# Four chained graph layers on one core: the third layer's aggregation as three products of split parts

## The edit

Third layer: `x` is kept as two fp32r parts, `x2_hi` and `x2_lo`. They are made in the second layer, the high part by ScalarE and the low part by VectorE. Each half unit's `mix` (128x512) is copied to fp32r by ScalarE (`mix_hi`), and GpSimd subtracts to get `mix_lo`. The product becomes hi*hi + lo*hi + hi*lo, three fp32r products per tile, and it comes four halves after the transposes (`LAGP`) instead of two. There are six `mix` buffers instead of four. Exp and scale work on halves of a row. The adjacency rows arrive as quarters in four buffers, instead of as whole rows in two. The transposes of a chunk's first half need only the first halves of the scaled rows. The residual `x` is subtracted as two parts, which is one more VectorE operation per chunk, and so is the sum of the two halves' denominators.

Projections: the normalised rows are read back from DRAM (`x3c`), and k, v, q and skip each get a PSUM bank of their own. Before, v and q shared one.

```diff
+MIX = 6
...
+        spread_to = [turned[1][:, :], pair[0][:, CW:QW], pair[1][:, 0:CW], pair[1][:, CW:QW]]
...
+        x2_lo = sb("x2_lo", [P, N], F32R)
+        x2_hi = sb("x2_hi", [P, N], F32R)
...
-        rows2 = [sb(f"rows2_{i}", [P, N], F32, l2) for i in range(HT)]
+        rows2 = [sb(f"rows2_{k}", [P, QW], F32, l2) for k in range(NQ)]
...
-        mix = [sb(f"mix{k}", [P, 2, HW], F32, l2) for k in range(4)]
+        mix_at = ExitStack()
+        mix = [sb(f"mix{k}", [P, 2, HW], F32, mix_at) for k in range(MIX)]
+        mix_at.close()
+        mix_lo = [sb(f"mix_lo{k}", [P, 2, HW], F32R, l2) for k in range(MIX)]
+        mix_hi = [sb(f"mix_hi{k}", [P, 2, HW], F32R, l2) for k in range(MIX)]
...
+        LAGP = 4
+        NRM = 4
+        RS = 2 * UNITS
+        N_TAU = UNITS * (HC + 2)
...
+            def load_x3c(j):
+                for b in range(2):
+                    sp.wait_ge(x3_saved[b], 16 * (j + 1))
+                wait(sp, x3_turn, j - 1)
+                src = rest_dram[1, 2 * j:2 * j + 2, :, :].rearrange("c p n -> p c n")
+                sp.dma_start(x3c[j % 2][:, :].rearrange("p (c n) -> p c n", c=2), src).then_inc(x3c_in[j % 2], 16)
...
+                ahead, n = tau + NQ - 1, tau - UNITS
+                if NQ <= ahead < UNITS * HC:
+                    sp.wait_ge(sc2_out, ahead - NQ + 1)
+                    load_rows2(ahead)
...
-                pe.wait_ge(mix_done, r + 1)
+            def mix_product(r):
+
+                c, v = divmod(r, RS)
+                o = mix_sums[c % 2][:, 0:HW]
+                if v == 0:
+                    wait(pe, fin2, FIN2 * (c - 1))
+                if c == 0 and v % 4 == 0:
+                    pe.wait_ge(x2_lo_done, v // 2 + 2 if v < 14 else NC)
+                pe.wait_ge(mix_hi_done, r + 1)
                 for m in range(2):
-                    t = 4 * v + 2 * s + m
-                    mm = pe.matmul(mix_sums[b][:, 0:HW], xa[:, t * D:(t + 1) * D], mix[(2 * v + s) % 4][:, m, :],
-                                   start=(t == 0), stop=(t == NT - 1))
+                    t = 2 * v + m
+                    d = slice(t * D, (t + 1) * D)
+                    pe.matmul(o, x2_hi[:, d], mix_hi[r % MIX][:, m, :], start=(t == 0), stop=False)
+                    pe.matmul(o, x2_lo[:, d], mix_hi[r % MIX][:, m, :], start=False, stop=False)
+                pe.wait_ge(mix_lo_done, r + 1)
+                for m in range(2):
+                    t = 2 * v + m
+                    d = slice(t * D, (t + 1) * D)
+                    mm = pe.matmul(o, x2_hi[:, d], mix_lo[r % MIX][:, m, :], start=False, stop=(t == NT - 1))
                 mm.then_inc(mix_mm, 1)
...
+            def unit2(tau):
+                jj, u = divmod(tau, UNITS)
+                for half_ in range(2):
+                    r = 2 * (tau - LAG2) + half_
+                    if EARLY2 <= tau < UNITS * HC:
+                        scores2(jj, jj % 2, u, half_)
+                    if 0 <= r < RS * HC:
+                        turn2_of(r)
+                    if 0 <= r - LAGP < RS * HC:
+                        mix_product(r - LAGP)
...
+            def project_kv(j):
                 pe.wait_ge(x3t_done, j + 1)
                 if j > 0:
-                    pe.wait_ge(pp_dve, PPD * (j - 1) + 1)
-                pe.matmul(turned[1][:, :], wk[:, :], x3t[j % 2][:, :], start=True, stop=True).then_inc(pp_mm, 1)
+                    pe.wait_ge(pp_act, PPA * (j - 1) + 3)
+                columns(j, turned[1], wk)
+                if j > 0:
+                    pe.wait_ge(pp_dve, PPD * (j - 1) + 2)
+                rows(j, sums, wv)
...
+            def exp2_half(jj, i, half_):
                 n = HT * jj + i
-                act.wait_ge(max2, n + 1)
-                act.activation(prob[b][i][:, :], prob[b][i][:, :], ACT.Exp, bias=negmax2[:, i:i + 1],
-                               accum_out=den2[:, i:i + 1]).then_inc(exp2, 1)
-                act.wait_ge(exp2, n + 1)
-                act.wait_ge(nrm_chain, 3 * (n + 1))
-                act.activation(prob[b][i][:, :], prob[b][i][:, :], ACT.Copy,
+                m = slice(half_ * N // 2, (half_ + 1) * N // 2)
+                if half_ == 0:
+                    act.wait_ge(max2, n + 1)
+                act.activation(prob[jj % 2][i][:, m], prob[jj % 2][i][:, m], ACT.Exp, bias=negmax2[:, i:i + 1],
+                               accum_out=den2[:, i, half_:half_ + 1]).then_inc(exp2, 1)
...
+            def mix_high(r):
+                act.wait_ge(mix_done, r + 1)
+                wait(act, mix_mm, r - MIX + 1)
+                act.copy(mix_hi[r % MIX][:, :, :], mix[r % MIX][:, :, :]).then_inc(mix_hi_done, 1)
...
+            def unit2(tau):
+                jj, u = divmod(tau, UNITS)
+                r = 2 * (tau - LAG2)
+                if 0 <= r - 1 < RS * HC:
+                    mix_high(r - 1)
+                if u == 0 and 0 <= jj - 1 < HC:
+                    exp2_half(jj - 1, 1, 0)
+                if u in (1, 2) and 0 <= jj - 1 < HC:
+                    scale2_half(jj - 1, 1, u - 1)
+                if u == 4 and jj < HC:
+                    exp2_half(jj, 0, 0)
+                if u in (5, 6) and jj < HC:
+                    scale2_half(jj, 0, u - 5)
+                if 0 <= r < RS * HC:
+                    mix_high(r)
+                if u == 0 and 0 <= jj - 1 < HC:
+                    exp2_half(jj - 1, 1, 1)
+                if u == 4 and jj < HC:
+                    exp2_half(jj, 0, 1)
+                if u == 5 and jj >= 2:
+                    agg2_evict(jj - 2)
...
+            def mix_low(r):
+                pool.wait_ge(mix_hi_done, r + 1)
+                pool.tensor_tensor(mix_lo[r % MIX][:, :, :], mix[r % MIX][:, :, :], mix_hi[r % MIX][:, :, :].bitcast(F32),
+                                   ALU.subtract).then_inc(mix_lo_done, 1)
...
+                dve.wait_ge(rows2_in[k], 16 * (HT * jj + i + 1))
                 wait(dve, turn2, 2 * UNITS * (jj - 2) + 4 * k + 4)
                 m = slice(k * QW, (k + 1) * QW)
-                dve.tensor_tensor_reduce(prob[b][i][:, m], pair[k % 2][:, :], rows2[i][:, m], beta2, -3.0e38,
+                dve.tensor_tensor_reduce(prob[b][i][:, m], pair[k % 2][:, :], rows2[k][:, :], beta2, -3.0e38,
...
+            def x2_low(j):
+                dve.wait_ge(x2_hi_done, j + 1)
+                dve.wait_ge(xn_done, CT * (j + 1))
+                m = slice(CW * j, CW * j + CW)
+                dve.tensor_tensor(x2_lo[:, m], xa[:, m], x2_hi[:, m].bitcast(F32), ALU.subtract).then_inc(x2_lo_done, 1)
...
-            def mix_tiles(r, slot, v, s, c):
+            def mix_tiles(r):
+                c, v = divmod(r, RS)
+                k = v // 2
                 dve.wait_ge(turn2, r + 1)
-                dve.wait_ge(cols2_in[v % 4], 16 * (UNITS // 4 * c + v // 4 + 1))
-                wait(dve, mix_mm, r - 3)
+                dve.wait_ge(cols2_in[k % 4], 16 * (UNITS // 4 * c + k // 4 + 1))
+                wait(dve, mix_mm, r - MIX + 1)
                 for m in range(2):
-                    t = 4 * v + 2 * s + m
-                    ins = dve.scalar_tensor_tensor(mix[(2 * v + s) % 4][:, m, :], cols2[v % 4][:, 2 * s + m, :],
-                                                   dis[:, t:t + 1], turned[slot][:, m * HW:(m + 1) * HW],
+                    t = 2 * v + m
+                    ins = dve.scalar_tensor_tensor(mix[r % MIX][:, m, :], cols2[k % 4][:, t % 4, :],
+                                                   dis[:, t:t + 1], turned[r % 2][:, m * HW:(m + 1) * HW],
                                                    ALU.mult, ALU.add)
                 ins.then_inc(mix_done, 1)
...
+            def finish2(c):
+                o, m = mix_sums[c % 2], slice(HW * c, HW * c + HW)
+                fin.round(c)
+                dve.wait_ge(nat2, c + 1)
+                for i2 in range(HT):
+                    fin.add(dve.tensor_scalar(lin2[:, i2 * P:(i2 + 1) * P], o[:, i2 * P:(i2 + 1) * P],
+                                              dis[:, HT * c + i2:HT * c + i2 + 1], None, ALU.mult))
+                fin.sync()
+                fin.link(dve.scalar_tensor_tensor(lin2[:, :], x2_lo[:, m].bitcast(F32), negsig2, lin2[:, :], ALU.mult, ALU.add))
+                fin.link(dve.scalar_tensor_tensor(res2[:, :], x2_hi[:, m].bitcast(F32), negsig2, lin2[:, :], ALU.mult, ALU.add))
...
+            for tau in range(N_TAU):
+                jj, u = divmod(tau, UNITS)
+                r = 2 * (tau - LAG2)
+                if 0 <= r < RS * HC:
+                    mix_tiles(r)
+                if u == 1 and 0 <= jj - 1 < HC:
+                    norm2(jj - 1, 1)
+                if u == 5 and jj < HC:
+                    norm2(jj, 0)
+                if EARLY2 <= tau < UNITS * HC:
+                    quarter2(jj, jj % 2, u)
+                if tau == 6:
+                    x2_low(NC - 2)
+                    x2_low(NC - 1)
+                if 0 <= r < RS * HC:
+                    mix_tiles(r + 1)
```

(191 more changed lines are left out.)

218 lines of the change are left out of this document (61 added, 157 removed).

## The computation

```python
def _L2(t, x, adj, alpha, beta):                 # the third of four layers
    deg = jnp.clip(adj.sum(axis=1), 1.0)
    dis = deg ** (-0.5)
    adj_norm = dis[:, None] * adj * dis[None, :]
    diffusion = adj_norm @ x - x
    norms = jnp.maximum(jnp.linalg.norm(x, axis=-1), 1e-8)
    sim = x @ x.T / (norms[:, None] * norms[None, :])
    attn = jax.nn.softmax(beta * sim * adj, axis=1)
    return diffusion + jax.nn.sigmoid(alpha) * (attn @ x - x)

x = _layernorm(x + _L0(x, adj))                  # x is (4096, 128), adj is (4096, 4096)
x = _layernorm(x + _L1(x, adj))
x = _layernorm(x + _L2(x, adj))
x = _layernorm(x + _L3(x, adj))                  # four heads, q, k, v and skip projections
```

## The kernel as it stood

| | us |
|---|---|
| time, median of 3 runs | 2044.4 (2043.44 to 2045.3) |
| time of the profiled execution | 2045.29 |
| span of its profile | 2043.5 |
| PE busy in the span | 1990.2 (97%) |
| DVE busy | 1749.6 (86%) |
| ACT busy | 1334.1 (65%) |
| POOL busy | 698.6 (34%) |

### Its profile

How to read it: one execution, slowest core, us unless ns; L and a number is a source line. 1 busy time by engine, 2 the same in 40 slices (tenths; PEclk the granted TensorE clock), 3 DMA queues, 4 the chain that set the end, 5 groups by cost and what they waited for, 6 DMA issues and landing times.

```text
span 2043.5 us, 37443 instructions
## 1 busy us (share of the span) xinstructions
PE 1990.2 (97%) x14080; PEld 1513.2 (74%) x14080; DVE 1749.6 (86%) x3583; ACT 1334.1 (65%) x1643; POOL 698.6 (34%) x384
## 2 busy tenths in 40 slices
PE   8999989988999999999999999999999999999997
PEld 3444577867888888888767777777777777777775
DVE  5998889976888888887688999999999999999996
ACT  0000168755454544443379999999999999999996
POOL 1331242330000000000463455555555464545421
PEclk9999999998999999999999999999999999999999
DMA  9888889957777777776542222232322332322300
GB/s 365 317 298 298 303 314 344 357 220 278 260 266 271 276 263 260 261 269 198 168 145 72 90 79 71 97 99 64 101 69 78 99 90 73 93 76 79 98 13 6
DMA packets 104737, 366.69 MB, mean 179 GB/s; under 512 B 9201, under 2 KB 31217, under 8 KB 100465
## 3 DMA queue, kind: packets, MB, share of 16 engines
q1 hardware_dynamic: 103792, 362.20, 51.2%
q0 software_dynamic: 768, 2.10, 0.3%
HBM read 353.78 MB, written 10.49 MB: 178 GB/s over the span
## 4 chain that ended last, share of the span: by engine, by line
PE 87%; DVE 7%; POOL 3%; ACT 2%; issue 1%; DMA 0%; SPq 0%; ACTq 0%; DVEq 0%; POOLq 0%
PE turned L803 23%; PE pair L786 12%; PE sums L820 12%; PE pair L611 10%; PE turned L674 5%; PE turned L683 5%; PE sums L683 5%; DVE low L1256 3%; PE pair L576 3%; PE pair L578 3%; PE pair L577 3%; PE sums L829 1%; POOL rstd L1091 1%; POOL var_e L1089 1%; PE pair L768 1%
## 5 line engine op out<-in xcount | busy, mean ns | idle before, releaser
L803 PE MATMUL turned<-ident,score 128*128 128x128 f32 x4096 | 525.8, 275 | 0.7 <-ACT probt L1033 0.4
L1024 ACT ACTIVATE score<-score,negmax 128x2048 f32<-128x2048 f32 x256 | 512.7, 2005 | 16.0 <-DVE negmax L1496 7.2
L803 PEld LDWEIGHTS turned<-ident,score 128*128 128x128 f32 x4096 | 464.7, 142 | 73.5 <-issue 36.5
L1033 ACT COPY probt<-turned 128x512 f32<-128x512 f32 x704 | 372.2, 593 | 75.5 <-PE turned L803 71.0
L1483 DVE CUSTOM_DVE_ANT_0 score<-pair,mask 128x1024 f32<-128x1024 f32 x256 | 306.7, 1218 | 30.1 <-PE pair L786 29.1
L1483 DVE CUSTOM_DVE_ANT_0 score<-pair,xb 128x1024 f32<-128x1024 f32 x256 | 306.9, 1218 | 29.1 <-PE pair L786 29.1
L786 PE MATMUL pair<-keys,qs 128*128 128x512 f32 x1024 | 326.2, 426 | 4.1 <-DVE qmax L1483 3.1
L1089 POOL TENSOR_SCALAR var_e<-mv 128x2 f32<-128x2 f32 (+1 forms) x48 | 40.2, 837 | 810.8 <-DVE mv L1425 461.5
L1146 POOL TENSOR_SCALAR mask<-rows 128x1024 bf16<-128x1024 f32 x64 | 232.5, 3633 | 92.9 <-DMA rows<-in_adj_rows 89.3
L1146 POOL TENSOR_SCALAR xb<-rows 128x1024 bf16<-128x1024 f32 x64 | 232.5, 3632 | 72.7 <-DMA rows<-in_adj_rows 69.2
L1380 DVE SCALAR_TENSOR_TENSOR mix<-cols,dis,turned 128x256 f32<-128x256 f32 x512 | 222.1, 476 | 37.8 <-PE turned L674 36.0
(11 more groups left out here) (138 smaller groups left out, 2734.8 us busy)
## 6 DMA issues: line engine op xcount, KB each, us to landing
raw<-in_adj_cols SPq DMA_DIRECT2D x128, 1024.0 KB, 5.0
rows<-in_adj_rows SPq DMA_DIRECT2D x32, 2048.0 KB, 7.6
cols<-in_adj_cols SPq DMA_DIRECT2D x128, 512.0 KB, 4.7
rows<-in_adj_rows SPq DMA_DIRECT2D x128, 512.0 KB, 4.3
qs<-q_dram SPq DMA_DIRECT2D x128, 64.0 KB
q_dram<-q_out SPq DMA_DIRECT2D x8, 512.0 KB, 3.6
rest_in<-rest_dram SPq DMA_DIRECT2D x16, 256.0 KB, 6.1
xa<-in_x SPq DMA_DIRECT2D x4, 512.0 KB, 10.8
```

The source lines that it names most:

```text
L803: mm = pe.transpose(turned[slot][:, m * P:(m + 1) * P], score[s % 2][:, t * P:(t + 1) * P], ident[:, :])
L1024: act.activation(score[s % 2][:, m], score[s % 2][:, m], ACT.Exp, bias=negmax3[:, s % 2:s % 2 + 1], accum_out=den3[:, h, half_, i:i + 1]). ...
L1033: act.copy(probt[:, 4 * q:4 * q + 4, i * P:(i + 1) * P], turned[bank_no[STEPS * jj + s, q] % 3][:, :].rearrange("p (m n) -> p m n", m=4))\
```

## Timing with the edit

Slower: a run takes 1.4% more time than it did.

| | before | changed |
|---|---|---|
| time, median of 4 runs, us | 2044.83 (2043.44 to 2045.3) | 2073.35 (2070.35 to 2076.45) |
| ratio to before | | 1.0142, 95% interval 1.0127 to 1.0157 |
| span of the profile, us | 2043.5 | 2074.7 |
| PE busy, us | 1990.2 | 1970.7 |
| DVE busy, us | 1749.6 | 1816.2 |

A forecast was written before the change was run, and what follows sets the result against it. TensorE sets the pace; after the change three engines lie within 5%. Savings of 31 us in the chunks and 5 us in the projections, less 2 us for the parts of x: 34 us, giving 2010 us, range 1990 to 2042.

The forecast's parts named there:

- VectorE's work per chunk: Third layer: VectorE's 26.7 us per chunk were to become 27.5 us with two more operations.
- A term that was put at nothing: Third layer, from last score to last transpose: the forecast sum held no term for this stretch.
- The strongest way to the other side: GpSimd and VectorE hinder one another streaming from SBUF: half 2.05 us, not 1.98, about 2060 us; slower had chance 0.12.
- TensorE's gain: Third layer: six fp32r products replace four fp32 mix instructions, saving 0.2 us per half; TensorE needs 28.5 us per chunk.
- The old share of 0.85 us: Third layer: the four removed fp32 mix instructions took about 0.21 us each, 0.85 us per half.
- The forecast chunk of 29.5 to 30 us: Third layer: three engines within 5% of each other give this chunk time, about 2 us saved per chunk.
- ScalarE fits in as forecast: Third layer: ScalarE goes from 15.3 to about 27 us per chunk, with halved exps and scales and 16 copies.
- the forecast 31 us: Third layer: about 2 us saved in each of 15.5 full chunks.
- The parts of `x`: Second layer: making them costs ScalarE and VectorE about 10 us, mostly beside TensorE, counted as 2 us.
- The projections: Projections with a PSUM bank per product: some waits go, about 5 us saved.

## Afterwards

### Why the prediction was wrong

The forecast was 2010 us with a range of 1990 to 2042, against 2044 before; 2073 us were measured. The main cause: the subtractions that the change puts on GpSimd make a VectorE instruction with two inputs in SBUF that begins beside one wait until the subtraction ends. With the subtractions taken away, which leaves the low part of `mix` out of the result, the kernel took 2024.3 us. With them kept, and these VectorE instructions rewritten to read at most one tensor from SBUF, it took 2031.3 us. The changed kernel took 2073.4.

**The step that failed: VectorE's work per chunk.** It was put at 26.7 us plus two more operations, 27.5 us, by durations from a kernel in which GpSimd was nearly idle in that layer (3.32 of 50 us). Busy time of the twelve chunks from the first score product of chunk 3 to that of chunk 15, in the kernel before, in the changed one, and in the changed one without the subtractions (us; PE, PEld, DVE, ACT, POOL, PE clock, DMA share, GB/s):

```profile
529.02:913.86 384.84, 384.84 (x2139) 331.20 (x2137) 319.75 (x781) 183.67 (x84) 19.93 (x49) 1.00 0.75 267
```

```profile
531.30:931.49 400.19, 366.27 (x2523) 317.77 (x2522) 365.68 (x817) 295.70 (x348) 266.55 (x242) 1.00 0.78 257
```

```profile
527.70:892.32 364.62, 363.18 (x2523) 318.31 (x2521) 325.97 (x817) 295.67 (x348) 19.94 (x48) 1.00 0.86 281
```

Per chunk DVE is busy 26.6 us before, 30.5 changed and 27.2 without the subtractions. So the added instructions cost little more than half a microsecond, less than the 0.8 us assumed, although there are three of them in a chunk and not two (the sum of the halves' denominators comes twice). The other 3.3 us are waiting. By the groups over the whole layer they are the two norm products, twice per chunk (means 563 and 739 ns instead of 160), `res` (1285 instead of 485) and `lin` (1048 instead of 485): 2 x (0.40 + 0.58) + 0.80 + 0.56 = 3.3 us per chunk. Nearly all of it reached the chunk, which takes 33.3 us and only 30.4 us without the subtractions. A wait as short as 1 us wasn't absorbed: TensorE then idled 1.11 us before its transposes. By the code, the transposes and the scores have two PSUM buffers each (`turned`, `pair`), so TensorE can run only little ahead of VectorE; more buffers were not tried.

**A term that was put at nothing: the end of the layer.** From the last score to the last transpose the changed kernel took 41.7 us instead of 31.9, with the subtractions taken away 31.8, and with the instructions rewritten 36.8. GpSimd's longest row of subtractions lies there: `lin` waited for three of them, TensorE stood idle for 4.32 us, and then ran at the lower clock (0.50 granted from 998 to 1003 us). By my estimate about 5 of the 9.8 us are the clock's and the rest is waiting.

**The strongest way to the other side was the right one, and it was priced and weighted too low.** It said that GpSimd and VectorE hinder one another when both stream from SBUF, so that a half takes 2.05 us and the kernel about 2060 us; slower had 12 chances in 100. The half took 2.08 us on average (33.3 / 16) and the kernel 2073 us. It looked for the cost in the wrong place, in a slower subtraction and in stretched `mix` instructions. The subtraction took 1.31 us, under the 1.37 us assumed, and `mix` stayed at 473 ns. The 128x1 norm products, which do almost nothing, and the 256-column `res` and `lin` paid. The page of the Trainium skill "SBUF — State Buffer", section "Who interferes with whom", states the rule: VectorE and GpSimd share a port pair, a VectorE instruction with two SBUF inputs contends with a GpSimd one that reads SBUF, and whichever issues first has the pair for the whole instruction while the other fully blocks. By that rule, `mix` (one input in PSUM) was safe and the norm products were not; the trace agrees, with 741.92 us for the end of the waiting product and 741.89 us for the end of the subtraction. In one place it goes further: the section "Summary: rules for kernel authors" of the same page of the Trainium skill has the second instruction blocked until the first finishes, and here one `lin` was held until three subtractions had ended. The measurement decides.

**The trace of the kernel before had the price in it, in the first layer.** There DVE adds two tiles from SBUF and POOL adds a number to 128x4 values, from the timeline of the kernel before:

```profile
204.77 2.26 DVE L1237 TENSOR_TENSOR tree<-raw 128x2048 f32<-128x2048 f32 x1
...
209.22 3.00 DVE L1295 TENSOR_SCALAR xb<-res,mv,rstd 128x128 f32<-128x128 f32 x4 [0.21 <-POOL rstd L1091]
...
204.94 2.17 POOL L1089 TENSOR_SCALAR var_e<-mv 128x4 f32<-128x4 f32 x1 [10.22 <-DVE mv L1288]
...
209.16 2.72 POOL L1103 TENSOR_TENSOR part<-part,pairs 128x512 f32<-128x512 f32 x2
```

The tiny POOL instruction took 2.17 us and ended 0.08 us behind DVE's addition (207.11 and 207.03 us). The same line with 128x2 values takes 227 ns in the third layer. And DVE's `xb`, 128x128 `tensor_scalar`, took 0.75 us each beside POOL's additions, where the same form takes 0.34 us with POOL idle. Two means of one form that differ by more than its size explains are the sign of a wait inside the busy time. No wait view lists it, because no semaphore is involved.

**TensorE's gain had the right sign and was put too high.** It was forecast as 0.2 us per half unit, 28.5 us per chunk. The period of an unhindered half is 1.84 us in the changed kernel (score starts at 740.61 and 742.45) against 1.98 before, so 0.14 us. The six fp32r products were put at 0.66 us by the pace of the transposes and took 0.79 us (741.66 to 742.45), since the second starts only 0.2 us behind the first. The old share of 0.85 us was found beside "six other instructions", where the timeline has seven, three score products and four transposes. A chunk was taken as 16 equal halves, 31.7 us; it measured 32.1 us, as one half in each is longer. Sixteen halves of 1.84 us and the same 0.4 us make 29.8 us for TensorE alone, by my estimate. The 0.6 us from there to the 30.4 us that a chunk took without the subtractions were not traced further.

The forecast chunk of 29.5 to 30 us was nearly reached when the waits were gone: 30.4 us without the subtractions, 30.5 us with the rewritten instructions, so 1.7 and 1.6 us less than before instead of 2. ScalarE fits in as forecast and set no pace: 295.70 / 12 = 24.6 us per chunk, under the 27 assumed. In place of the forecast 31 us, the steady part would have saved 27 us (first to last score 474.3 us without the subtractions, 500.9 before).

**The small terms.** The parts of `x` delayed the third layer by 3.0 us (forecast: 2). The projections were to save 5 us, and the stretch from the last transpose to the first score of the next layer grew by 2.9 us, in which the last products of the longer lag lie too: a bank per product took waits away, but the normalised rows now come back from DRAM, and PE waits for them for 6.5 us (`PE pair L748 <- DMA x3c<-rest_dram`), a wait that the kernel before doesn't have. With the fp32 product put back, the copies and subtractions left out and everything else kept, the kernel took 2048.8 us, 4 us more than before, so these terms are real but not the cause.

### What to carry to other kernels

Before work is moved to GpSimd, list the VectorE instructions that run beside it and read two tensors from SBUF, however small, and price each at up to one GpSimd instruction, and at more than one where GpSimd has a queue of ready work (three were seen here). Give these instructions a per-partition scalar or a PSUM operand in place of the second SBUF tensor: here that turned a kernel 1.4% slower than the old one into one 0.6% faster, with the same arithmetic. One SBUF input alone is no safeguard: the 128x1 norm products as `tensor_scalar` kept 214 ns beside the subtractions, but two fp32 `tensor_scalar` of 128x128 took 2.46 us instead of 0.60. When an engine's busy time rises by more than its new instructions explain, compare the mean durations of the same shape, since such waits count as busy.

### What was not expected of the hardware

- A VectorE instruction can wait for several GpSimd instructions in a row: `lin`, 0.49 us alone, took 3.87 us, while three subtractions of about 1.25 us ended. It happened once, in the last chunk, where GpSimd had twelve subtractions in a row.
- Instructions of 128x1 are hit as hard as large ones: 0.16 us became up to 1.28 us (min/median/max of the second norm product over the layer: 158/1095/1278 ns).
- After waits of 3.06 and 4.32 us at the end of the layer TensorE ran at the lower clock, three halves in 6.2 to 6.3 us instead of 3 x 1.15. So a wait on VectorE cost its own length and, by my estimate, up to 2.8 us more.
- fp32r products of 256 columns, each with a weight load of its own, start 0.11 to 0.12 us apart (740.03, 740.14 and 740.26 us in the changed kernel), the same pace as the 128-column transposes. Only the second of six is 0.20 us behind the first (739.83 and 740.03 us).
